# Second pass of a pair-interaction kernel: 56 of 100 items turned (32 summed by GpSimd), two sums to a session, transposes copied ahead of ScalarE's sums

### What does this kernel compute?

```python
e = jnp.stack([tbl_0[ids[:, 0]], ..., tbl_39[ids[:, 39]]], axis=1)        # 512 x 40 x 64
p, q = e[:, rowidx], e[:, colidx]                                         # 780 pairs
z = jnp.einsum('bie,fie,bif->bi', p, param, q)                            # 512 x 780
h = jnp.concatenate([z, dense_ctx], axis=1)
h = jnp.maximum(h @ W_top1 + b_top1, 0.0)                                 # 796 -> 512
h = jnp.maximum(h @ W_top2 + b_top2, 0.0)                                 # 512 -> 256
y = h @ W_top3                                                            # 256 -> 1
```

### What was edited?

- G groups go from 8 to 16: the second pass has 44 F, 24 B and 32 G items (before: 60 F, 24 B, 16 G), the first 44 F, 32 X and 24 B. A fold has six instructions instead of seven, over the same elements, and its products lie in another order.
- G items stand at places 3 to 91 of the second pass (before: 3 to 93).
- Sums of the second pass run in sessions of two items instead of three.
- The transposes' copies stand ahead of B sums that fall due at the same item, and these sums stand one item later.
- The splitting of the first layer's weights (W) moves from the start to behind items 4 to 7, and its loads behind the arrival of the third couple.
- Turned blocks that are left at the end are transposed between the blocks of the first dense layer, and used last. There is one more turned block of G sums, and one F block less.

GATHER_LEAD (30), FOLD_RING (4), G_RING (8) and the rule that orders folds and gathers stay.

```diff
-G_GROUPS = [(4, 0), (5, 0), (6, 0), (8, 4), (10, 4), (12, 4), (14, 4), (16, 4)]
+G_GROUPS = [(4, 0), (5, 0), (6, 0)] + [(c, 4) for c in range(8, 19)] + [(19, 0), (19, 4)]
-B_RANGES, G_RANGE = [(14, 94), (6, 98)], (3, 93)
+B_RANGES, G_RANGE = [(14, 94), (6, 97)], (3, 91)
...
-FOLDS = 7
+FOLDS = 6
...
+W1_AT = [4, 5, 6, 7]
...
+    usual = 2 if SUMS[at] >= ITEMS else 3
+    for size in range(1, min(usual + 1, len(SUMS) - at) + 1):
         if block_ends(SUMS[at + size - 1]):
             return size
-    return 3
+    return usual
...
-TURNS = sorted(TURNS + [("G", 0, OF["G"][-1])], key=lambda x: x[2])
+TURNS += [("G", x, OF["G"][Z_WINDOWS * (x + 1) - 1]) for x in range(ZA - ZX)]
+TURNS.sort(key=lambda x: x[2])
...
-    steps, groups, taken, done, late, turned = [("W", c) for c in range(W1_CHUNKS)], 0, 0, 0, [], 0
+    steps, groups, taken, done, late, turned = [], 0, 0, 0, [], 0
...
             steps.append(("T", groups))
             groups += 1
+        while late and n > late[0] + SUM_BEHIND:
+            steps.append(("R", late.pop(0)))
         steps.append(("M", n))
+        if n in W1_AT:
+            steps.append(("W", W1_AT.index(n)))
         taken += kind(n) in "FX"
         if kind(n) == "B":
             late.append(n)
-        while late and n >= late[0] + SUM_BEHIND:
-            steps.append(("R", late.pop(0)))
...
+                if c == 2:
+
+                    sp.wait_ge(kept_in[2], 16 * 2 * PASS_BT)
                     for x in range(W1_CHUNKS):
                         sp.dma_start(w1_raw[:, x, :], w1[:, x, :]).then_inc(w1_in[x], 16)
...
-                for step in range(FOLDS - PASS_BT):
+                for step in range(FOLDS - 1):
...
-                for i in range(PASS_BT):
-
-                    to = g_cols[:, i, :].rearrange("q (j o r) -> q o j r", j=2, o=2)[:, :, :, 4 * g:4 * g + 4]
-                    pair = g_prod[:, at + i].rearrange("q o (j r) f -> q o j r f", j=2)
-                    nc.gpsimd.tensor_tensor(to, pair[:, :, :, :, 0], pair[:, :, :, :, 1], ALU.add).then_inc(folded, 1)
+
+                x, w = g // (Z_WINDOWS // 2), 4 * (g % (Z_WINDOWS // 2))
+                to = g_cols[:, x].rearrange("q i (d o r) -> q (i d) o r", d=2, o=2)[:, :, :, w:w + 4]
+                pair = g_prod[:, at:at + PASS_BT].rearrange("q i d o (r f) -> q (i d) o r f", r=4)
+                nc.gpsimd.tensor_tensor(to, pair[:, :, :, :, 0], pair[:, :, :, :, 1], ALU.add).then_inc(folded, 1)
...
                         if b >= FOLD_RING:
                             dve.wait_ge(folded, FOLDS * ((b - FOLD_RING) // PASS_BT + 1))
...
+            at_end = [n for what, n in STEPS[STEPS.index(("S", SUMS[-1])):] if what == "C"]
...
+                elif what == "C" and n not in at_end:
                     turn_sums(n)
...
-            order = [ZA, *range(ZF - 1), *range(ZA + 1, ZB), ZX, ZF - 1]
-            for b in order:
+            turned_z_blocks = [turned_z(n)[0][1] for n in range(len(TURNS))]
+            last = [turned_z_blocks[n] for n in at_end]
+            order = [b for b in range(ZB) if b not in last and b != ZF - 1] + [ZF - 1] + last
+            for at, b in enumerate(order):
+                if at < len(at_end):
+                    turn_sums(at_end[at])
```

More of the change, by code:

```diff
@@ L122 @@
 ZX = ZF
-ZA = ZF + 1
+ZA = ZX + 2 * len(G_GROUPS) // Z_WINDOWS
 DENSE_COL = 16 * len(B_GROUPS)
-FOLDS = 7
+FOLDS = 6
 ZC = -(-(DENSE_COL + DENSE) // P)
@@ L128 @@
 W1_CHUNKS = -(-ZB // 2)
-assert 2 * len(G_GROUPS) == Z_WINDOWS
+assert 2 * len(G_GROUPS) % Z_WINDOWS == 0
 def pair_index(i, j):
@@ L176, in window @@
 def window(n):
[L178 to L182, removed]
+    at = OF["X"].index(n) if kind(n) == "X" else OF["F"].index(n) % NF
+    return at // Z_WINDOWS + ZX * (kind(n) == "X"), at % Z_WINDOWS
 def block_ends(n):
[L186 to L189, removed]
+    return window(n)[1] == Z_WINDOWS - 1 or kind(n) == "F" and OF["F"].index(n) % NF == NF - 1
 def ended(n):
@@ L212, in session @@
 def session(at):
-    for size in range(1, min(4, len(SUMS) - at) + 1):
+    usual = 2 if SUMS[at] >= ITEMS else 3
+    for size in range(1, min(usual + 1, len(SUMS) - at) + 1):
         if block_ends(SUMS[at + size - 1]):
             return size
-    return 3
+    return usual
 def group_at(n):
@@ L301, in build @@
         b_prod = sb("b_prod", [P, B_RING, 2, 8, EMB])
-        g_prod = sb("g_prod", [P, FOLD_RING, 2, 8, EMB])
+        g_prod = sb("g_prod", [P, FOLD_RING, 2, 2, 4 * EMB])
         z_cols = sb("z_cols", [P, BT, ZC * P])
-        g_cols = sb("g_cols", [P, PASS_BT, P])
+        g_cols = sb("g_cols", [P, ZA - ZX, PASS_BT, P])
         w1_hi = sb("w1_hi", [P, W1_CHUNKS, 2 * H1], f32r)
@@ L311, in build @@
         b2_sb = sb("b2_sb", [P, H2 // P])
-        w1_raw = g_prod[:].rearrange("p x o j f -> p x (o j f)")
+        w1_raw = g_prod[:].rearrange("p x d o f -> p x (d o f)")
         w2_sb = e_pairs[:, 8:8 + H1 // P, batch_half(0)]
@@ L369, in turned_z @@
                 return (slice(None), ZA + x, slice(0, BATCH)), BATCH
-            return (slice(None), ZX, batch_half(PASSES - 1)), HALF
+            return (slice(None), ZX + x, batch_half(PASSES - 1)), HALF
         @block.sync
@@ L418, in fold @@
                 at = PASS_BT * g % FOLD_RING
-                part = g_prod[:, at:at + PASS_BT].rearrange("q i o j f -> q (i o j) f")
+                part = g_prod[:, at:at + PASS_BT].rearrange("q i d o (r f) -> q (i d o r) f", r=4)
                 pool.wait_ge(prod_done, OF["G"][PASS_BT * g + 1] + 1)
-                for step in range(FOLDS - PASS_BT):
+                for step in range(FOLDS - 1):
                     size = EMB >> (step + 1)
@@ L426, in fold @@
                       .then_inc(folded, 1)
-                pool.wait_ge(folded, FOLDS * g + FOLDS - PASS_BT)
-                for i in range(PASS_BT):
-                    to = g_cols[:, i, :].rearrange("q (j o r) -> q o j r", j=2, o=2)[:, :, :, 4 * g:4 * g + 4]
-                    pair = g_prod[:, at + i].rearrange("q o (j r) f -> q o j r f", j=2)
-                    nc.gpsimd.tensor_tensor(to, pair[:, :, :, :, 0], pair[:, :, :, :, 1], ALU.add).then_inc(folded, 1)
+                pool.wait_ge(folded, FOLDS * g + FOLDS - 1)
+                x, w = g // (Z_WINDOWS // 2), 4 * (g % (Z_WINDOWS // 2))
+                to = g_cols[:, x].rearrange("q i (d o r) -> q (i d) o r", d=2, o=2)[:, :, :, w:w + 4]
+                pair = g_prod[:, at:at + PASS_BT].rearrange("q i d o (r f) -> q (i d) o r f", r=4)
+                nc.gpsimd.tensor_tensor(to, pair[:, :, :, :, 0], pair[:, :, :, :, 1], ALU.add).then_inc(folded, 1)
             g = 0
@@ L504, in _ @@
                         dve.wait_ge(kept_in[KEPT_COUPLES.index(COUPLES * p + x)], 16 * 2 * PASS_BT)
+                    u = psum[:, item_bank(n):item_bank(n) + 2, :]
+                    e = kept[:, PASS_BT * p + i:PASS_BT * p + i + 1, :] if m < KEPT else kept_last[:, i:i + 1, :]
                     if kind(n) == "B":
-                        to = b_prod[:, b % B_RING]
                         if b >= B_RING:
                             dve.wait_ge(summed, b - B_RING + 1)
+                        nc.vector.tensor_tensor(b_prod[:, b % B_RING].rearrange("q o j f -> q o (j f)"), u,
+                                                e.to_broadcast([P, 2, 4 * P]), ALU.mult).then_inc(prod_done, 1)
                     else:
-                        to = g_prod[:, b % FOLD_RING]
                         if b >= FOLD_RING:
                             dve.wait_ge(folded, FOLDS * ((b - FOLD_RING) // PASS_BT + 1))
[L513 to L516, removed]
+                        e = e.rearrange("q o (d f) -> q o d f", d=2).to_broadcast([P, 2, 2, 2 * P])
+                        nc.vector.tensor_tensor(g_prod[:, b % FOLD_RING].rearrange("q d o f -> q o d f"),
+                                                u.rearrange("q o (d f) -> q o d f", d=2), e, ALU.mult)\
+                          .then_inc(prod_done, 1)
                 elif what == "S" and block_ends(n):
@@ L617, in turn_sums @@
                 else:
-                    pe.wait_ge(folded, FOLDS * len(G_GROUPS))
-                    parts = [g_cols[:, i, :] for i in range(PASS_BT)]
+                    pe.wait_ge(folded, FOLDS * (x + 1) * Z_WINDOWS // 2)
+                    parts = [g_cols[:, x, i, :] for i in range(PASS_BT)]
                 for at, part in enumerate(parts):
@@ L632, in _ @@
                     sum_products(n)
-                elif what == "C":
+                elif what == "C" and n not in at_end:
                     turn_sums(n)
@@ L642, in _ @@
                     pe.wait_ge(z_lo_done, max(ended(n) for n in SUMS if block_ends(n) and window(n)[0] == b))
-                if b >= ZX:
-                    turn = [x[:2] for x in TURNS].index(("G", 0) if b == ZX else ("B", b - ZA))
-                    pe.wait_ge(zc_lo_done, turn + 1)
+                if b in turned_z_blocks:
+                    pe.wait_ge(zc_lo_done, turned_z_blocks.index(b) + 1)
```

(4 more changed lines are left out.)

### Where does the old version spend its time?

The page is one execution under the profiler, slowest core; times in us unless marked ns, Lnnn a source line. Parts: engine busy times, 40 slices in busy tenths (PEclk is TensorE's granted clock), DMA queues, the critical chain, the costliest instruction groups (busy, mean ns, idle before and its releaser), DMA issues.

```text
span 342.0 us, 7963 instructions
## 1 busy us (share of the span) xinstructions
PE 307.9 (90%) x2638; PEld 188.0 (55%) x2638; DVE 247.0 (72%) x230; ACT 208.8 (61%) x1575; POOL 196.7 (58%) x221
## 2 busy tenths in 40 slices
PE   0049779979999999999998999999999999999997
PEld 0025446536566665656665566556555555566874
DVE  0514446856989899899967788989899899995010
ACT  1400001847998998999811587797896897882010
POOL 5777777777777777777773144787732606230000
PEclk9999999978999999999999999999999999999999
DMA  7922233533344244255342313442432321000000
GB/s 225 395 77 62 58 89 90 150 90 86 91 151 152 88 152 148 89 151 151 113 129 77 125 61 126 139 140 47 173 124 64 124 71 55 1 2 2 0 0 0
DMA packets 14999, 34.80 MB, mean 102 GB/s; under 512 B 4720, under 2 KB 5488, under 8 KB 14960
## 3 DMA queue, kind: packets, MB, share of 16 engines
q1 hardware_dynamic: 9840, 29.06, 24.6%
q0 software_dynamic: 5120, 5.25, 7.1%
HBM read 34.29 MB, written 0.00 MB: 100 GB/s over the span
## 4 chain that ended last, share of the span: by engine, by line
PE 79%; DVE 2%; ACT 2%; issue 1%; DVEq 0%
PE psum L575 33%; PE psum L601 17%; PE psum L587 17%; PE psum L557 3%; PE psum L657 2%; PE psum L649 2%; PE psum L651 2%; PE psum L650 2%; DVE prod L498 1%; ACT b_prod L465 1%; DVE b_prod L515 1%; PE psum L664 1%; PE psum L621 0%; ACT e_pairs L453 0%; DVE z_hi L520 0%
## 5 line engine op out<-in xcount | busy, mean ns | idle before, releaser
L465 ACT ACTIVATE b_prod<-b_prod 128x64 f32<-128x64 f32 x768 | 184.1, 242 | 28.0 <-DVE b_prod L515 27.7
L498 DVE TENSOR_TENSOR prod<-psum,e_pairs 128x1024 f32<-128x1024 f32 x136 | 160.9, 1218 | 50.6 <-PE psum L575 50.3
L575 PE MATMUL psum<-e_pairs,weights 64*128 64x256 f32 x1088 | 141.1, 395 | 8.1 <-ACT e_pairs L453 5.0
L465 ACT ACTIVATION_READ_ACCUMULATOR b_prod<-b_prod 128x1 f32 x768 | 144.0, 187 | 0.0
L575 PEld LDWEIGHTS psum<-e_pairs,weights 64*128 64x128 f32 x1088 | 104.6, 192 | 50.5 <-issue 35.6
L410 POOL DMA_INDIRECT gathered<-in_tbl,ids_sb x112 | 105.7, 944 | 33.8 <-issue 33.7
L601 PE MATMUL psum<-prod,sel_sb 128*32 128x256 f32 x1088 | 71.2, 391 | 4.3 <-DVE prod L498 4.3
L425 POOL TENSOR_TENSOR g_prod<-g_prod 128x1024 f32<-128x1024 f32 (+4 forms) x40 | 41.1, 1027 | 55.0 <-DVE g_prod L515 52.5
L587 PE MATMUL psum<-weights,e_pairs 64*128 64x512 f32 x256 | 68.2, 611 | 0.7 <-issue 0.7
L515 DVE TENSOR_TENSOR b_prod<-psum,kept 128x1024 f32<-128x1024 f32 x48 | 58.4, 1216 | 4.6 <-PE psum L587 4.6
L601 PEld LDWEIGHTS psum<-prod,sel_sb 128*32 128x32 f32 x1088 | 30.4, 111 | 45.4 <-DVE prod L498 20.8
(11 more groups left out here) (35 smaller groups left out, 102.5 us busy)
## 6 DMA issues: line engine op xcount, KB each, us to landing
weights<-in_chunks SPq DMA_DIRECT2D x50, 512.0 KB
g_prod<-in_w SPq DMA_DIRECT2D x4, 512.0 KB, 7.1
gathered<-in_tbl,ids_sb POOLq DMA_INDIRECT x112
kept<-in_tbl,ids_sb POOLq DMA_INDIRECT x32, 3.2
e_pairs<-in_w SPq DMA_DIRECT2D x1, 512.0 KB
kept_last<-in_tbl,ids_sb POOLq DMA_INDIRECT x16, 2.8
ids_sb<-in_idx SPq DMA_DIRECT2D x1, 80.0 KB, 1.9
ident_sb<-in_ident SPq DMA_DIRECT2D x1, 64.0 KB, 2.4
```

Of the source, the lines that this page charges most:

```text
L465: last = nc.scalar.activation(part, part, ACT.Copy, accum_out=z_cols[:, bt, col + x:col + x + 1])
L498: nc.vector.tensor_tensor(prod[:, f % PROD_RING].rearrange("q o j b -> q j o b"), u, e, ALU.mult)\
L575: last = nc.tensor.matmul(psum[:, item_bank(n) + o, HALF * j:HALF * (j + 1)], weights[rows, ring, at + P * j:at + P * (j + 1)], e_pairs[ro ...
```

### How fast was the old version?

| | |
|---|---|
| median of 3 runs | 343.7 us (341.83 to 344.04) |
| the profiled execution | 343.85 us, span 342.0 us |
| busy, share of the span | PE 90%, VectorE 72%, ScalarE 61%, GpSimd 58% |
| 200 to 240 us: busy in 40 us | PE 39.99, VectorE 36.60, ScalarE 32.17, GpSimd 26.35 |
| 240 to 280 us | PE 39.99, VectorE 36.88, ScalarE 33.20, GpSimd 17.54 |
| 310 to 325 us | PE 15.00, VectorE 2.39, ScalarE 0.96, GpSimd 0.00 |
| 160 to 325 us, L575 (products of F and X items) | 560 matmuls, 70.0 us |
| chain that ended last | PE 79%, VectorE 2%, ScalarE 2% of the span |
| first product matmul (L575) | starts at 21.45 us |

### What was expected?

GpSimd was taken as the limit: 19 us of stalls end the second pass near 326 us instead of 311, despite its faster pace; +15 us, less 1 or 2 from ahead, gives 356.5 us, range 348 to 362.

### Faster or slower?

The edit cost 4.1% of the run time.

The kernel after the change takes 357.5 us (median of 4 runs, 356.74 to 358.37), against 343.8 us before: a ratio of 1.0413, 95% interval 1.0366 to 1.0459. The span of the profiled execution goes from 342.0 to 355.3 us.

What follows compares the result with a forecast made beforehand.

Steps and rivals of the forecast that it cites:

- TensorE's saving of 8 us: Second pass: TensorE loses 16 items' sums at 0.50 us each, 8 us or 0.08 us for a place.
- the step: Second pass: VectorE needs 1.22 us plus the blocks' ends, taken as 1.25 us a place against 1.286; about 4 us gained.
- GpSimd's list: Second pass: folds of 5.85 us and gather blocks of 10 us finish fold 7 at 266 us, stalling VectorE some 19 us.
- The mis-sized term: The start and ScalarE's earlier copies: 2 us gained, beside the second pass's 4 us.
- The other side: Second pass: waits overlap with unseen slack and GpSimd keeps pace, the 6 us gained stand: 337 us; faster by over 1%: 0.12.
- this one term: Second pass: whether GpSimd keeps pace with folds and gathers, or stalls VectorE and TensorE some 19 us as predicted.

### Why was the prediction right?

The prediction was 356.5 us with a range of 348 to 362 and 0.82 on slower; the measured time is 357.5 us.

**The main cause.** In the second pass (100 items, at places 0 to 99) GpSimd sums 16 groups of G items (a fold of 5.7 us each) and also issues the last 24 gathers, in three blocks of eight (10 us each). A block delays the folds behind it. VectorE may not write a group's products before the fold two groups earlier is done, and it works through its steps in order, so it stood still for 16.8 us, in pieces of 4.3, 5.5 and 6.9 us, and TensorE behind it. With the 24 gathers left out, all 16 folds kept, the kernel took 337.4 us, and its span was 19.7 us shorter than the changed kernel's. Step by step, in medians: 341.7 us for the kernel before, 343.7 with only the other parts of the change, 337.4 with 16 groups and sessions of two sums but without the 24 gathers, 357.5 with them. The first three were measured on one chip; the changed kernel's time is from beside a kernel before of 343.8 us.

**What the matmuls give back.** The prediction said that VectorE would hold the pace at 1.25 us a place, so that TensorE's saving of 8 us would bring 4. Without the late gathers, VectorE's G products at places 6 and 89 begin at 188.52 and 290.86 us, 1.233 us a place (before 1.286). Over 100 places that is 5 us: the step holds, its term was about a microsecond short. Where these matmuls alone differ in the medians (343.7 to 337.4 us) it is 6.3 us; some 0.9 us of that stands ahead of the second pass, and what makes it is open.

**GpSimd's order.** The prediction added up GpSimd's list: fold 0 near 189 us, ahead of the gathers of couples 34 and 35, fold 7 done at 266 us, the product at place 53 some 19 us late. Measured: fold 0 at 189.7 us, fold 7 done at 265.1 us, and that product at 265.2 against 246.6 us without the late gathers, 18.6 us late. From there the prediction let the second pass end near 326 us (its own terms, 266 and 47 places of 1.25 us, give 325), 15 us later than before. The last G product begins at 310.6 us, and with the 11 items from it on at 1.233 us the pass ends near 324 us, an estimate, against 311. With the gathers of couples 34 and 35 put ahead of fold 0 the kernel took 353.1 us; with the folds shortened from 5.7 to 3.3 us by leaving out their first addition, 342.2 us (one timing). Each way the waiting fell by what GpSimd's list gives, to within 2 us: to 12.5 and to 4.4 us. In its timeline folds and gathers follow one another and never overlap. The Trainium skill, PSUM — Partial Sum Buffer, Engine vs sequencer instructions, says that the queues of ScalarE, VectorE and GpSimd are strictly first in, first out. The trace agrees.

**The share that isn't a wait for GpSimd.** The three waits sum to 16.8 us, the delay to 19.7. Set against the kernel without the late gathers, product by product, the delay grows by the three waits and in two more stretches: from 10.0 to 11.6 us between 244 and 255 us, and from 18.6 to 19.7 between 265 and 276 us. Both lie behind a wait, and in both TensorE's granted clock was down to 0.50 (1.2 instead of 2.4 GHz). It had been busy for 0.66 us of the 5 before the first and 1.07 of the 5 before the second. Busy time in two stretches of 5 us (granted clock behind POOL), and 12 matmuls of turned items at the lower and at the full clock:

```profile
245.00:250.00 5.00, 4.66 (x16) 2.96 (x18) 4.52 (x5) 2.52 (x21) 4.46 (x7) 0.50 0.29 102
265.00:270.00 5.00, 3.42 (x8) 1.58 (x10) 4.71 (x4) 0.00 (x0) 4.76 (x5) 0.50 0.00 0
```

```profile
266.58 5.23 PE L592 MATMUL psum<-weights,e_pairs 64*128 64x512 f32 x12 [5.51 <-DVE g_prod L519]
...
281.72 2.74 PE L592 MATMUL psum<-weights,e_pairs 64*128 64x512 f32 x12
```

These two stretches make 2.7 of the missing 2.9 us. That the lower clock is their cause is read from the trace and wasn't tested by itself.

**The mis-sized term.** The prediction took 2 us from the start and from ScalarE's earlier copies. With only these parts of the change, 8 groups of G items and sessions of three, the kernel took 343.7 us against 341.7 us for the kernel before on the same chip, 0.5% slower (interval 0.2% to 0.8%). So this term had the wrong sign, although in the two profiled executions the first G product of the second pass comes 1.4 us earlier after the whole change (183.01 against 184.36 us). In the trace the weights' loads of the first dense layer are issued behind the third couple, whose transposes start 1.0 us earlier; the fourth couple's start 2.3 us later, and behind the splitting of these weights on VectorE the kernel is 5.3 us behind the profiled kernel before. That execution loses this lead again between 70 and 80 us, 3 us of it because TensorE's granted clock was 0.60 to 0.72 there. It took 343.85 us, 2.2 us more than the median of 341.7, so a comparison with its trace doesn't show where the half per cent arises. Which of the parts costs the half per cent is open; they weren't tried one by one. Nor was the price of sessions of two sums measured alone, nor a deeper ring of G products.

**The other side.** The way in which the time would have been 337 us was that GpSimd kept pace. With the 24 gathers left out it did, and the kernel took 337.4 us: the outcome hung on this one term. That the two numbers agree to 0.4 us is partly luck. The forecast took 6 us off 343.7. Against the kernel before on the same chip the gain is 4.3 us, of which the matmuls give about 6 and the other parts take 2.

### What carries over to other kernels?

An engine that is 58% busy on average isn't 42% free in the stretch where work is added: write down its instruction list there, with the durations of the trace, and follow the lag behind the engine that waits for it. Where a helper engine has two duties, blocks of the one must be shorter than the slack that the ring gives the other, or stand where the engine is idle; in this kernel a 10 us block met about 1 us of slack for each group and a ring two groups deep. Here a rule of positions with a fixed lead of 30 items put fold 0 before gathers that could have run in the 14.5 us of idle time ahead of it; moving them there took 4 of the 20 us back.

### What did the runs show of the hardware?

- Issuing an indirect DMA held GpSimd for 0.94 us, with 0.30 us of idle time between two of them (none before a fold); a block of eight takes 9.7 us, from 195.64 to 205.34, and the 24 some 29 us of its list.
- The Trainium skill, GPSIMD Engine Reference, Elementwise — side-by-side cycle accounting, gives 4497 ns for an addition of 2048 elements on GpSimd and 2293 ns on VectorE. The trace agrees, at half the size: the first addition of a fold (1024 elements of a partition) takes 2.36 us, against 1.22 us for VectorE's multiplication, 1.9 times as long (the page: 1.96).
- VectorE's multiplication (one operand in PSUM, one in SBUF) took the same 1.22 us with twice as many folds beside it.
- After 5 us in which TensorE was busy for only 0.66 us, its granted clock was 0.50 in the next 5 us, and four matmuls L592 took 2.08 us instead of 1.13. Without the late gathers it stood at 1.00 from 200 to 280 us.
